# A four-layer block with routed experts: low parts of the early experts on VectorE, experts of the tiles held in TensorE's registers, another order of stages

## What was changed

Low parts of the early experts and of the first two shared chunks are made by VectorE in one `scalar_tensor_tensor` (raw x 256 - high) each; ScalarE makes the high part of all ten and no longer scales raw weights in place; gpsimd has no part in it. The experts of the tiles are packed four to a word by VectorE, TensorE loads the twelve words into registers ahead of the tiles, and takes each expert by shift and mask. Some waits of TensorE in the tiles are left out or moved to another semaphore. The list of stages is in another order.

```diff
-BY_ACT = (0, 1, 2, 3, 4, 9)
+NQ = -(-NT // 4)
...
         ORDER = """
-            h_stats:0 constants h_stats:1 h_rows:0 keys0 h_tr:0 values0 q0:0 qb0:0 h_rows:1 max0:0 h_tr:1
-            ternary q0:1 qb0:1 h_stats:2 max_tr0:0 exp0:0 ehi:0 max0:1 pv0:0 h_stats:3 max_tr0:1 elo:0 o0:0 exp0:1
...
-            f_tr:1 max0:3 f_up:1 f_stats:0 ehi:4 f_act:1 elo:4 f_norm:0 elo:5 pv0:2 f_stats:1 max_tr0:3 f2_rows:0 o0:2 o_tr:2
-            elo:6 exp0:3 f2_int:0 f2_tr:0 pv0:3 f_norm:1 elo:7 o0:3 go:2 f2_rows:1 x1:2 f2_int:1 ehi:9 f_rows:2 o_tr:3 go:3
+            h_stats:0 constants h_rows:0 h_stats:1 keys0 h_tr:0 q0:0 qb0:0 max0:0 h_rows:1 values0 h_tr:1
+            ternary max_tr0:0 q0:1 qb0:1 exp0:0 ehi:0 max0:1 pv0:0 h_stats:2 h_stats:3 max_tr0:1 elo:0 o0:0
...
+            f_rows:1 q0:3 elo:3 qb0:3 exp0:2 f_tr:1 max0:3 f_stats:0 f_up:1 ehi:4 f_act:1 elo:4 f_norm:0 ehi:5
+            ehi:6 pv0:2 f_stats:1 max_tr0:3 f2_rows:0 o0:2 o_tr:2 exp0:3 elo:5 f2_int:0 f2_tr:0 pv0:3 f_norm:1
+            ehi:7 elo:6 o0:3 go:2 f2_rows:1 elo:7 x1:2 f2_int:1 ehi:8 o_tr:3 elo:8 f_rows:2 go:3 f_tr:2 x1:3
...
# gpsimd
-            def low_expert(e):
-                hi, lo = out_of(e, 0), out_of(e, 1)
-                if e in BY_ACT:
-                    gp.wait_ge(*scaled_by_act(e))
-                else:
...
-                    link(gp.tensor_scalar(hi, eraw[e % 2], WS, 0.0, ALU.mult, ALU.add))
-                    link(gp.tensor_scalar(eraw[e % 2], eraw[e % 2], WS, 0.0, ALU.mult, ALU.add))
-                gp.tensor_tensor(lo, eraw[e % 2], hi, ALU.subtract).then_inc(we_lo, 1)
-            def low_shared(c):
-                gp.wait_ge(we_hi, 2 * len(BY_ACT) + c + 1)
-                gp.tensor_tensor(wl[:, c, :], raw[:, c, :], wh[:, c, :], ALU.subtract).then_inc(wl_done, 1)
# ScalarE, high_expert and high_shared
-                act.wait_ge(we_hi, scaled_by_act(e)[1] - 1)
-                nc.scalar.activation(eraw[e % 2], eraw[e % 2], ACT.Copy, scale=WS).then_inc(we_hi, 1)
...
-                act.wait_ge(wh_done, c + 1)
-                nc.scalar.activation(raw[:, c, :], raw[:, c, :], ACT.Copy, scale=WS).then_inc(we_hi, 1)
# VectorE
+            def low_expert(e):
+                dve.wait_ge(we_hi, e + 1)
+                v.scalar_tensor_tensor(out_of(e, 1), eraw[e % 2], WS, out_of(e, 0), ALU.mult, ALU.subtract).then_inc(we_lo, 1)
...
-                v.tensor_scalar(eti, etf, float(E - 1), None, ALU.min).then_inc(tab_ready, 1)
+                step(v.tensor_scalar(etf, etf, float(E - 1), None, ALU.min))
+                step(v.scalar_tensor_tensor(quad, four[:, :, 3], float(E), four[:, :, 2], ALU.mult, ALU.add))
+                step(v.scalar_tensor_tensor(quad, quad, float(E), four[:, :, 1], ALU.mult, ALU.add))
+                v.scalar_tensor_tensor(quads, quad, float(E), four[:, :, 0], ALU.mult, ALU.add).then_inc(tab_ready, 1)
...
+                if stage == "elo":
+                    low_expert(b)
+                elif stage == "slo":
+                    low_weights(b)
# TensorE
             def gate_up(i, e):
-                pe.wait_ge(*row_load(i))
                 if i >= 2:
-                    pe.wait_ge(h32_done, NSH + i - 1)
+                    pe.wait_ge(hl_done, NSH + i - 1)
+                if i % 2 == 0:
+                    pe.wait_ge(*row_load(i))
...
             def hidden_columns(i):
-                pe.wait_ge(hh_done, NSH + i + 1)
-                pe.wait_ge(hl_done, NSH + i + 1)
-                if i >= 2:
-                    pe.wait_ge(ht_evac, i - 1)
+                if i + 2 >= NT:
+                    pe.wait_ge(hl_done, NSH + i + 1)
...
             def tile_down(i, e):
                 pe.wait_ge(ht_evac, i + 1)
-                if i >= 2:
+                if i == NT - 1:
                     pe.wait_ge(out_evac, i - 1)
...
+            pe.wait_ge(tab_ready, 1)
+            four_experts = [pe.value_load(quads[0:1, q:q + 1], min_val=0, max_val=E ** 4 - 1) for q in range(NQ)]
+            def expert(i):
+                return (four_experts[i // 4] >> (4 * (i % 4))) & (E - 1)
...
-            expert = {}
             for i in range(-2, NT + 2):
                 if 0 <= i + 1 < NT:
-                    gate_up(i + 1, expert[i + 1])
-                if i + 2 < NT:
-                    expert[i + 2] = pe.value_load(eti[0:1, i + 2:i + 3], min_val=0, max_val=E - 1)
+                    gate_up(i + 1, expert(i + 1))
                 if 0 <= i - 1 < NT:
                     hidden_columns(i - 1)
                 if 0 <= i - 2 < NT:
-                    tile_down(i - 2, expert[i - 2])
+                    tile_down(i - 2, expert(i - 2))
```

More of the change, by code:

```diff
@@ L240, in flamingo_kernel @@
         etf = wTl[:, 752:752 + NT]
-        eti = wTl[:, 799:799 + NT].bitcast(I32)
+        four = wTl[:, 752:752 + 4 * NQ].rearrange("p (q j) -> p q j", j=4)
+        quad = wTl[:, 800:800 + NQ]
+        quads = wTl[:, 812:812 + NQ].bitcast(I32)
         cwt = wTl[:, 940:940 + NT]
@@ L341, in flamingo_kernel @@
         ORDER = """
-            h_stats:0 constants h_stats:1 h_rows:0 keys0 h_tr:0 values0 q0:0 qb0:0 h_rows:1 max0:0 h_tr:1
-            ternary q0:1 qb0:1 h_stats:2 max_tr0:0 exp0:0 ehi:0 max0:1 pv0:0 h_stats:3 max_tr0:1 elo:0 o0:0 exp0:1
-            h_rows:2 o_tr:0 pv0:1 ehi:1 elo:1 weights1 o0:1 go:0 h_tr:2 x1:0 keys1 q0:2 o_tr:1 qb0:2 go:1 h_rows:3
-            f_rows:0 h_tr:3 f_tr:0 ehi:2 x1:1 values1 ehi:3 elo:2 f_up:0 f_act:0 elo:3 max0:2 f_rows:1 q0:3 qb0:3 max_tr0:2 exp0:2
-            f_tr:1 max0:3 f_up:1 f_stats:0 ehi:4 f_act:1 elo:4 f_norm:0 elo:5 pv0:2 f_stats:1 max_tr0:3 f2_rows:0 o0:2 o_tr:2
@@ new lines, in flamingo_kernel @@
+            ternary max_tr0:0 q0:1 qb0:1 exp0:0 ehi:0 max0:1 pv0:0 h_stats:2 h_stats:3 max_tr0:1 elo:0 o0:0
+            o_tr:0 exp0:1 h_rows:2 ehi:1 weights1 elo:1 pv0:1 o0:1 h_tr:2 go:0 x1:0 keys1 q0:2 o_tr:1 qb0:2 go:1
+            h_rows:3 h_tr:3 f_rows:0 ehi:2 x1:1 values1 ehi:3 f_tr:0 elo:2 f_up:0 f_act:0 max0:2 max_tr0:2
+            f_rows:1 q0:3 elo:3 qb0:3 exp0:2 f_tr:1 max0:3 f_stats:0 f_up:1 ehi:4 f_act:1 elo:4 f_norm:0 ehi:5
+            ehi:6 pv0:2 f_stats:1 max_tr0:3 f2_rows:0 o0:2 o_tr:2 exp0:3 elo:5 f2_int:0 f2_tr:0 pv0:3 f_norm:1
@@ new lines, in flamingo_kernel @@
+            ehi:7 elo:6 o0:3 go:2 f2_rows:1 elo:7 x1:2 f2_int:1 ehi:8 o_tr:3 elo:8 f_rows:2 go:3 f_tr:2 x1:3
+            f_up:2 down:0 f_rows:3 ehi:9 f_act:2 x2:0 f2_tr:1 x_rows:0 f_tr:3 f_up:3 f_stats:2 f_act:3 down:1
+            f_norm:2 x2:1 x_tr:0 q1:0 x_rows:1 f_stats:3 x_tr:1 qb1:0 elo:9 max1:0 max_tr1:0 f2_rows:2 f2_int:2
+            q1:1 qb1:1 exp1:0 f2_tr:2 down:2 f_norm:3 x2:2 f2_rows:3 x_rows:2 pv1:0 max1:1 x_tr:2 o1:0 max_tr1:1
+            f2_int:3 q1:2 f2_tr:3 rinit qb1:2 max1:2 down:3 p_rows:0 p_tr:0 x2:3 exp1:1 x_rows:3 wp:0 x_tr:3
@@ L356, in flamingo_kernel @@
+            x3:0 pv1:1 max_tr1:2 o1:1 q1:3 p_rows:1 p_tr:1 qb1:3 max1:3 r_rows:0 wp:1 x3:1 max_tr1:3 r_tr:0
+            r_lo:0 exp1:2 r_rows:1 shi:0 router:0 xhl:0 lg:0 pv1:2 r_tr:1 o1:2 slo:0 exp1:3 router:1 r_lo:1
+            p_rows:2 pv1:3 shi:1 lg:1 p_tr:2 xhl:1 slo:1 o1:3 p_rows:3 wp:2 p_tr:3 wp:3 x3:2 r_rows:2 x3:3
+            r_tr:2 r_lo:2 router:2 lg:2 xhl:2 r_rows:3 r_tr:3 rz:0 router:3 lg:3 rt:0 rz:1 r_lo:3 xhl:3 rt:1"""
         order = [(w.split(":")[0], int(w.split(":")[1]) if ":" in w else None) for w in ORDER.split()]
@@ L431, in stored @@
             return st_we[e % 2], 16 * (e // 2 + 1)
-        def scaled_by_act(e):
-            return we_hi, 2 * (BY_ACT.index(e) + 1)
         def row_load(i):
@@ L673, in biased @@
                     gp.tensor_tensor(xbp[:, s, :], X[:, t, :], biases[kind], ALU.add).then_inc(biased_ready[kind], 1)
-            def low_expert(e):
-                hi, lo = out_of(e, 0), out_of(e, 1)
-                if e in BY_ACT:
-                    gp.wait_ge(*scaled_by_act(e))
-                else:
-                    gp.wait_ge(*loaded(e))
-                    if e >= 2:
-                        gp.wait_ge(*stored(e - 2))
-                    link(gp.tensor_scalar(hi, eraw[e % 2], WS, 0.0, ALU.mult, ALU.add))
-                    link(gp.tensor_scalar(eraw[e % 2], eraw[e % 2], WS, 0.0, ALU.mult, ALU.add))
-                gp.tensor_tensor(lo, eraw[e % 2], hi, ALU.subtract).then_inc(we_lo, 1)
-            def low_shared(c):
-                gp.wait_ge(we_hi, 2 * len(BY_ACT) + c + 1)
-                gp.tensor_tensor(wl[:, c, :], raw[:, c, :], wh[:, c, :], ALU.subtract).then_inc(wl_done, 1)
-            for stage, b in order:
[L694 to L698, removed]
+            for stage, b in order:
+                if stage in ("keys0", "keys1"):
                     build_low_keys(int(stage[-1]))
@@ L1391, in tile_compare @@
                                      scan[:, 0, E:2 * E].unsqueeze(1).broadcast_to([P, NT, E]), ALU.is_ge))
+                step(v.memset(wTl[:, 752 + NT:752 + 4 * NQ], 0.0))
                 step(v.tensor_reduce(etf, ge[:, :, 1:GV], axis=AX.X, op=ALU.add))
```

(17 more changed lines are left out.)

## The program it belongs to

```python
x = x + tanh(g_xattn[0]) * L0_xattn(layernorm(x), ctx, mask)
x = x + tanh(g_ffn[0]) * L0_ffn(layernorm(x))          # ternary weights, int8 activations, 256 -> 1024 -> 256
x = x + tanh(g_xattn[1]) * L1_xattn(layernorm(x), ctx)
x = x + tanh(g_ffn[1]) * L1_ffn(layernorm(x))

def L1_ffn(x):                                          # 16 experts, 4 of them per row, inner size 176
    probs = softmax(x @ gate_w.T); topk_w, topk_idx = top_k(probs, 4); topk_w /= topk_w.sum()
    shared = (silu(g) * u) @ shared_down.T * sigmoid(x @ shared_gate_vec.T)     # g, u = x @ shared_gate_up.T
    for e in range(16): acc += (silu(x @ wg[e]) * (x @ wu[e])) @ w_d[e].T * combine[:, e]
    return shared + acc
```

## The kernel as it stood

| | us |
|---|---|
| median of three runs (471.23 to 475.62) | 474.8 |
| the profiled execution, its time / its span | 471.58 / 469.8 |
| PE busy | 332.6 (71%) |
| VectorE (DVE) busy | 316.7 (67%) |
| ScalarE (ACT) busy | 219.4 (47%) |
| gpsimd (POOL) busy | 199.0 (42%) |
| issue, share of the chain that ended last | 15% |

### One profiled run, no edit

One profiled execution on the slowest core, in us unless ns is written; L12 is line 12 of the kernel. 1 busy time (PEld: TensorE's weight loads), 2 busy tenths in 40 slices (PEclk: granted clock), 3 DMA queues, 4 the chain that ended last, 5 costly groups with the idle time before them and its releaser, 6 DMA issues.

```text
span 469.8 us, 7256 instructions
## 1 busy us (share of the span) xinstructions
PE 332.6 (71%) x2080; PEld 223.8 (48%) x2080; DVE 316.7 (67%) x777; ACT 219.4 (47%) x414; POOL 199.0 (42%) x263
## 2 busy tenths in 40 slices
PE   0848997682764553668979586999477999999700
PEld 0635785351554322455859453566244555555400
DVE  2698759978684999898784487766546444444336
ACT  1205456794933675853345333555224555555400
POOL 2632448725543733120401312778503444444533
PEclk9987799985777878886999758999979999999955
DMA  6984480395731011900801100585394567555274
GB/s 206 415 283 114 125 279 11 106 328 188 247 108 53 0 55 54 365 22 1 265 1 39 50 1 14 187 244 185 110 165 116 125 114 144 123 128 103 72 299 167
DMA packets 76709, 65.91 MB, mean 140 GB/s; under 512 B 49952, under 2 KB 68512, under 8 KB 76160
## 3 DMA queue, kind: packets, MB, share of 16 engines
q1 hardware_dynamic: 72880, 54.57, 40.6%
q0 software_dynamic: 3792, 10.88, 6.8%
HBM read 33.66 MB, written 27.18 MB: 130 GB/s over the span
## 4 chain that ended last, share of the span: by engine, by line
PE 37%; DVE 21%; issue 15%; POOL 10%; ACT 9%; DMA 5%; SPq 2%; POOLq 0%; ACTq 0%; DVEq 0%
POOL xs L728 6%; PE ps L1625 3%; PE ps L1890 3%; PE ps L1690 3%; PE ps L1681 2%; PE ps L1891 2%; PE ps L1892 2%; DVE mx L1155 2%; PE ps L1902 2%; PE ps L1919 2%; DMA early<-xs 2%; PE ps L1773 2%; PE ps L1664 1%; PE ps L1775 1%; ACT mid L800 1%
## 5 line engine op out<-in xcount | busy, mean ns | idle before, releaser
L733 POOL DMA_INDIRECT ys<-qhl,mid x47 | 46.2, 984 | 64.1 <-ACT qhl L991 63.0
L728 POOL DMA_INDIRECT xs<-early,mid x32 | 36.3, 1135 | 25.7 <-issue 25.7
L1544 DVE TENSOR_TENSOR late<-hT,late 128x176 f16<-128x176 f32 x47 | 16.8, 358 | 37.0 <-ACT late L983 37.0
L991 ACT ACTIVATE qhl<-ps,wT 128x256 f32<-128x256 f32 x47 | 22.2, 473 | 34.4 <-PE ps L1923 32.8
L616 POOL TENSOR_SCALAR ve<-mv 128x2 f32<-128x2 f32 x16 | 5.0, 312 | 76.9 <-DVE mv L1027 76.6
L1890 PE MATMUL ps<-early 128*128 x94 | 30.6, 326 | 6.9 <-DMA early<-xs 6.9
L1891 PE MATMUL ps<-early 128*128 x94 | 30.3, 322 | 0.0
L1892 PE MATMUL ps<-early 128*128 x94 | 30.1, 320 | 0.0
L1155 DVE TENSOR_REDUCE mx<-ps 128x8 bf16<-128x512 f32 x32 | 20.5, 684 | 6.3 <-PE ps L1641 6.0
L1664 PE MATMUL ps<-qhl,early 128*128 128x256 f16 x64 | 20.0, 312 | 6.3 <-ACT PT L790 3.3
L1551 DVE COPY late<-ps 128x384 f16<-128x384 f16 x47 | 16.7, 356 | 11.2 <-PE ps L1904 10.7
(11 more groups left out here) (291 smaller groups left out, 1070.6 us busy)
## 6 DMA issues: line engine op xcount, KB each, us to landing
early<-wx SPq DMA_DIRECT2D x10, 608.0 KB, 5.7
xs<-xhl SPq DMA_DIRECT2D x5, 1152.0 KB, 5.7
early<-ys SPq DMA_DIRECT2D x8, 512.0 KB, 6.5
wx<-late SPq DMA_DIRECT2D x5, 608.0 KB, 3.3
wx<-xhl SPq DMA_DIRECT2D x5, 608.0 KB, 3.3
late<-experts SPq DMA_DIRECT2D x6, 384.0 KB, 4.5
early<-w SPq DMA_DIRECT2D x2, 1024.0 KB, 11.0
early<-rows SPq DMA_DIRECT2D x1, 1664.0 KB, 15.3
```

Of the source, the lines that this page charges most:

```text
L728: gp.indirect_dma_start(xs, bass.IndirectOffsetOnAxis(idx[:, t, k:k + 1], 0), XRi[:, t, :], None, bounds_check=XROWS - 1).then_inc(scat_do ...
L733: gp.indirect_dma_start(ys, bass.IndirectOffsetOnAxis(tok[:, i:i + 1], 0), oev[:, i % NOUT, :], None, bounds_check=TOP * B * S + NT * P - ...
L991: nc.scalar.activation(oev[:, i % 4, :], ps[:, 6 + i % 2, 0:D], ACT.Copy, scale=cwt[:, i:i + 1]).then_inc(out_evac, 1)
```

## Measured

Change in run time: -5.8%.

The kernel after takes 444.69 us (median of 4 runs, 444.19 to 445.93); beside it on the same chip the kernel before took 473.01 us. The ratio is 0.9423, with a 95% interval of 0.9375 to 0.9471: 28 us faster, where 12 us had been forecast.

The account below looks back on a forecast made before the run. It took TensorE to set the pace in the routed tiles and VectorE to be the fullest engine before routing. From 474.8 us, 8 off in the tiles and 4 before routing gave about 463 us, range 448 to 476.

Parts of the forecast that it names:

- TensorE sets the pace of the tiles: Routed tiles, about 94 us for 47 tiles: TensorE limits them at 2.0 us each, gpsimd idling 48.8 us for outputs.
- the releaser that the profile names: TensorE's gap before the hidden transposes: the copy at L983, named as releaser, belongs to another tile and had long ended.
- 0.17 us of the 0.47 us gap, times 47: 8 us: Routed tiles: removing register load and waits wins 0.17 of 0.47 us lateness before the hidden transposes, 8 us in all.
- a shift and a mask at each use: Routed tiles, TensorE: price of dropping the register load, a shift and a mask wherever the expert is used; no separate size.
- The waits: Routed tiles: two or three semaphore waits fill TensorE's gap together with the register load; both priced within the 8 us.
- 0.9 us a tile to spare on the others: Routed tiles: ACT, VectorE and gpsimd have about 0.9 us a tile to spare, so TensorE's gain is kept.
- VectorE's 16 added us cost half of that, less the delays of norm factors: -4 us in all: Before routing: VectorE's added 16 us cost perhaps half on the chain, less norm-factor delays given back; net -4 us.
- 10 us for gpsimd's low parts on the chain: Before routing: four gpsimd low-part pieces (1.19, 1.21, 2.49, 2.45 us) and two shared of 1.6 us, near 10 us.
- late factors: Before routing: shorter gpsimd work gives back delays of small norm factors, offsetting VectorE's cost; no separate size.
- VectorE's fullness: Before routing: VectorE is the fullest engine of 50 to 250 us, at 80 to 86%.
- The new order, given no term of its own: Before routing: the new order of stages was included in the net -4 us, without its own size.
- The way to the other side: Slower case, about 490 us: TensorE's sequencer lags 0.2 us a tile (+9), VectorE's 16 against 10 (+6); slower by over 1%: 0.12.

## Looking back

### Why the prediction was wrong

The main cause of the measured 28 us is two things of about equal size. First, TensorE read each tile's expert from SBUF into a register in the middle of its matmuls (0.30 us for the load and 0.17 us for the two instructions behind it); without that load, and with nothing else changed in the tiles but where the registers come from, a tile takes 1.61 us and not 2.0, and the kernel 443.0 us and not 458.0. Second, VectorE took over the low parts of the weights in an order of stages that fits it: 13.4 us before the routing, of which neither the move (alone no gain in the old order, 462.9 us against 458.1) nor the order (alone 3.8 us faster) explains the whole. That the two work together is measured; by which waits and which stretched instructions is read from traces and in part open.

- **TensorE sets the pace of the tiles, and the releaser that the profile names is not the one.** Right. The gap before the transposes (the matmuls that turn the hidden columns) stood behind the register load; with the load put back alone the kernel took 450.4 us against 444.7, and with the load taken out and the old waits kept it took 443.0 us.
- **0.17 us of the 0.47 us gap, times 47: 8 us.** This is the failed term of the first half. The two halves measured apart give 13.3 and 15 us, 0.28 to 0.32 us a tile. The forecast kept most of the gap for a shift and a mask at each use; in the built program they stand once for a tile, in at most two register instructions of 0.04 us ahead of gate and up, and no gap is seen behind them. What was left to predict was the matmul stream itself, which adds up to about 1.61 us a tile from the spacing of its starts (6 x 0.15, 3 x 0.06, 5 x 0.11): 2.0 - 1.61 would have given 18 us, and the loop got 15.
- **The waits.** The forecast took load and waits as one price. They are not additive: the shortened waits gave 7.7 us with the load in place and nothing without it (443.0 us with the old waits, 444.7 with the new).
- **0.9 us a tile to spare on the others.** Right in substance: gpsimd's output scatters can start 1.28 us apart, as they do at the end of the stretch, against 2.0 us a tile before and 1.61 to 1.65 after. The chain of the kernel after is drawn through gpsimd all the same; each scatter starts 0.78 us after ScalarE's copy has ended, before and after the change, so gpsimd follows the pace and doesn't set it.
- **VectorE's 16 added us cost half of that, less the delays of norm factors: -4 us in all.** This is the failed step of the second half, and the larger miss: -13.4 us measured. Its 10 us for gpsimd's low parts on the chain were right (10.6 us in the trace), but VectorE's, put at half of 16 us, stand on the chain of the kernel after for 4.4 us only. And the forecast looked for gpsimd's harm in late factors, where there is harm in VectorE's own instructions, for which it had no term: the trace of before has the same 128 x 256 operation at 0.86 us in a stretch where gpsimd worked and at 0.35 us later, and one on two columns at 1.03 us on average. 17.9 us of such stretching went, more than the 14.2 us that VectorE took on for the ten experts. Some of it lay on the chain: at one place alone three VectorE instructions took 3.9 us more than at their best, each beside a long gpsimd one, with the chain standing on them. How much in all, no run settles: 34 us of short gpsimd instructions put back, which nobody waits for, stretched VectorE by 7.1 us, and the kernel's 447.2 us against 444.7 aren't clear of noise. Also without a term: ScalarE's high part and its scaling, with a wait for the raw weights, kept TensorE idle for 7.0 us at one place before; without the scaling and the wait it idled 3.7 us there. (VectorE's fullness, read as 80 to 86% of 50 to 250 us, is 78 to 86%.)
- **The new order, given no term of its own.** With the move in the old order, VectorE stood 7.6, 5.3 and 3.1 us behind ScalarE's high parts, and the kernel took 462.9 us, no gain on the 458.1 without the move. Three stages set later brought it to 453.2; the rest of the new order brought another 8.5 us.
- **The way to the other side.** It didn't come. That VectorE's added work would cost 6 us net has a likeness in the old order, where the move came out 4.8 us slower by the medians, but that isn't clear of noise, and what the trace shows there is waiting behind ScalarE and not the work itself. The other half, TensorE's sequencer falling behind over shifts and masks, doesn't occur.

The direction was right, the sum was 12 us where 28 were measured, and the range of 448 to 476 us missed 444.7 by 3 us.

### What to carry to other kernels

Where an engine's stream has a gap, add up the spacing of its own instructions and take that as the floor; a register load from memory in the middle of a matmul stream can cost all that lies above it, and semaphore waits beside it may cost nothing once it is gone. Before an engine is called the pace of a loop because the chain goes through it, measure how long after its supplier it starts: a lag that stays the same says that it follows. Before work is moved off gpsimd, compare VectorE instructions of one shape with gpsimd busy and idle: their difference comes back to VectorE's busy time, though not all of it to the total. When work moves to an engine that other stages depend on, its place in that engine's order must be moved too, behind whatever is ready, or the wait that nobody noticed on the old engine lands on the chain.

### What the runs showed of the hardware

- A VectorE instruction on 128 x 2 elements took 1.15 us beside a gpsimd instruction of 1.20 us (0.15 us at best), and one at L1200 up to 3.26 us. In the run with 34 us of gpsimd work in instructions of 304 columns VectorE was stretched by 7.1 us, with about as much work, mostly in instructions of 1216 columns, by 22.1 us. The Trainium skill, "SBUF — State Buffer", section "Who interferes with whom", has a VectorE instruction with at most one SBUF input and outside the two-port modes free of this; the lines at L1165 to L1167, with at most one input in SBUF, kept their 0.17, 0.25 and 0.42 us beside gpsimd's 2.49 us, and agree:

```profile
114.37 2.49 POOL L686 TENSOR_TENSOR xhl<-late,xhl 128x1216 f16<-128x1216 f32 x1
114.42 0.17 DVE L1165 TENSOR_SCALAR sm<-ps 128x16 f32<-128x16 f32 x1
114.63 0.25 DVE L1166 RECIPROCAL rc<-sm 128x16 f32<-128x16 f32 x1
114.91 0.42 DVE L1167 TENSOR_TENSOR oo<-ps,rc 128x256 f32<-128x256 f32 x1
```

- A register load from SBUF in TensorE's stream took its sequencer 0.30 us, with 0.17 us in two instructions behind it, and kept the next weight load from running ahead: 0.33 us of idle time a tile with the short waits (11.7 over 36), 0.47 us with the old ones (19.2 over 41), against 0.05 us at most in all but two tiles without the load, with the new waits as with the old.
- Output scatters of gpsimd took 0.97 us each and started 0.78 us after the end of the ScalarE copy they need; where several copies had ended ahead of it, they started 1.28 us apart, with 0.30 us between them.
